# Factors of the two top low butterfly stages: broadcast loads in place of selection matmuls

## The edit

Stages 5 and 6 (`LOW - 2` and `LOW - 1`) no longer have SEL steps. Their factors are loaded straight into SBUF, each row of weights repeated over the partitions that use it, by six DMAs for up and six for down on SyncE's queue, issued at the step FT behind the loads of X and of the first keys. The pieces for partitions with an odd bit are loaded one element further on, so that one stride fits all. Four steps SELB (stage, up or down) multiply them on VectorE; each takes both operands from SBUF. The loads of the small tables shrink accordingly. Since a SELB counts 0.5 in the weaving and a SEL 6, the steps that remain are spread anew among the SM steps.

```diff
@@ plan
-    sel = [("SEL", k, u) for k in range(LOW) for u in range(1 if k < 5 else 2 if k == 5 else 4)]
+    sel = [("SEL", k, 0) for k in range(LOW - 2)] + [("SELB", k, w) for k in (LOW - 2, LOW - 1)
+                                                      for w in range(2)]
...
-    prep += [("KS", 0, 2), ("KS", 0, 3)] + sel[4:9]
+    prep += [("KS", 0, 2), ("KS", 0, 3)] + sel[4:5]
     dst = steps("DST", 0, NI)
     for k in range(NI // 2):
-        prep += [dst[k]] + sel[9 + k:10 + k]
-    prep += sel[9 + NI // 2:] + steps("DTR", 0, 2)
+        prep += [dst[k]] + sel[5 + k:6 + k]
+    prep += steps("DTR", 0, 2)
@@ buffers
+        wtop = {(LOW - 2, 0): On[:, 0:1024], (LOW - 2, 1): mp[:, :, :].rearrange("p b d -> p (b d)"),
+                (LOW - 1, 0): hT[:, 4:8, :].rearrange("p t n -> p (t n)"),
+                (LOW - 1, 1): Wu[:, :, :].rearrange("p c n -> p (c n)")}
@@ sync
-            load("select", esel, select_in)
-            for k in range(LOW):
+            load("select", esel, select_in[0:64, 0:2 * (LOW - 2), :])
+            for k in range(LOW - 2):
...
+            def load_wtop(k, w):
+
+                n = 4 << k
+                src = (up_w, dn_w)[w][k].rearrange("(t q u) a c -> q t (u a c)", t=NI, u=1 << k)
+                dst = wtop[(k, w)].rearrange("p (t m) -> p t m", t=NI)
+                rows_of = P >> (LOW - k)
+                for q in range(1 << (LOW - 1 - k)):
+                    for c in range(2):
+                        at = (2 * q + c) * rows_of
+                        sp.dma_start(dst[at:at + rows_of, :, 0:n - c],
+                                     src[q:q + 1, :, c:n].to_broadcast([rows_of, NI, n - c])
+                                     ).then_inc(loaded[f"wtop{w}"], 16)
...
                     wait_filled(sp, "FT", 0, 0, 0)
                     for w in range(2):
                         load_keys(w)
+                    wait_filled(sp, "WT", 0, 0, 0)
+                    wait_filled(sp, "WT", 0, 1, 0)
+                    for w in range(2):
+                        for k in (LOW - 2, LOW - 1):
+                            load_wtop(k, w)
@@ gpsimd, C1
-                    wait_filled(pool, "SEL", LOW - 1, 3, 0)
+                    wait_filled(pool, "SEL", LOW - 3, 0, 0)
@@ vector
+                elif name == "SELB":
+
+                    n = 1 << b
+                    src = chain_odd if b % 2 else chain_even
+                    dst = chain_even if b % 2 else chain_odd
+                    dve.wait_ge(loaded[f"wtop{i}"], 16 * 6)
+                    d = dst[:, i, 0:2 * NI * n].rearrange("p (t a u) -> p t a u", a=2, u=n)
+                    f = wtop[(b, i)].rearrange("p (t u a c) -> p t a u c", t=NI, a=2, c=2)
+                    s = src[:, i, 0:NI * n].rearrange("p (t u) -> p t u", u=n).unsqueeze(
+                        2).to_broadcast([P, NI, 2, n])
+                    dve.tensor_tensor(d, f[:, :, :, :, 0], s, ALU.mult).then_inc(chain_ready, 1)
+                    dve.wait_ge(chain_ready, 2 * (b - LOW + 2) + i + 1)
@@ tensor
-                        pe.wait_ge(loaded["wlow"], 16 * 2 * LOW)
+                        pe.wait_ge(loaded["wlow"], 16 * 2 * (LOW - 2))
...
-                    wait_drained(pe, "SEL", LOW - 1, 3, 0)
+                    pe.wait_ge(chain_ready, 4)
```

More of the change, by code:

```diff
@@ L274, in flamingo_block @@
         wlow = hT[:, :, :].rearrange("p t n -> p (t n)")
-        wlow6 = hT[64:65, :, :].rearrange("o t n -> o (t n)").rearrange("o (w t n) -> o w t n", w=2,
-                                                                        t=NI)
-        esel = Vs[1][0:65].rearrange("p t h c -> p (t h c)")[:, 0:2 * LOW * P].rearrange(
+        wtop = {(LOW - 2, 0): On[:, 0:1024], (LOW - 2, 1): mp[:, :, :].rearrange("p b d -> p (b d)"),
+                (LOW - 1, 0): hT[:, 4:8, :].rearrange("p t n -> p (t n)"),
+                (LOW - 1, 1): Wu[:, :, :].rearrange("p c n -> p (c n)")}
+        esel = Vs[1][0:64].rearrange("p t h c -> p (t h c)")[:, 0:2 * (LOW - 2) * P].rearrange(
             "p (s m) -> p s m", m=P)
@@ L290, in wlow_of @@
         def wlow_of(k):
-            if k == LOW - 1:
-                return wlow6
             n = 64 << k
@@ L299, in flamingo_block @@
                   ("ident", "w0", "w1", "w2", "w3", "rows", "cols", "cols2", "mask", "select", "wexp", "wcon", "wlow",
-                   "stage79", "gate", "ones0", "ones1")}
+                   "wtop0", "wtop1", "stage79", "gate", "ones0", "ones1")}
         x_loaded = [sem(f"x_loaded{b}") for b in range(NB)]
@@ L323, in flamingo_block @@
         down_top_staged, ones_ready = sem("down_top_staged"), sem("ones_ready")
-        tri_ready = sem("tri_ready")
+        tri_ready, chain_ready = sem("tri_ready"), sem("chain_ready")
         dve_step, pool_step = sem("dve_step"), sem("pool_step")
@@ L895, in _ @@
                     pw = bank("SEL", b, i, 0)
[L896 to L901, removed]
+                    parts = [(w, 0, NI, 16 * n * w) for w in range(2)]
                     for w, t0, nt, at in parts:
@@ L1049, in _ @@
                         pe.wait_ge(loaded["select"], 16)
-                        pe.wait_ge(loaded["wlow"], 16 * 2 * LOW)
+                        pe.wait_ge(loaded["wlow"], 16 * 2 * (LOW - 2))
                     dst = take(name, b, i, 0)
                     n = 1 << b
[L1053 to L1058, removed]
+                    parts = [(wlow_of(b)[:, w], 16 * n * w) for w in range(2)]
                     for src, at in parts:
@@ L1063, in _ @@
                             ins = pe.matmul(dst[:, at:at + 2 * nt * n],
-                                            esel[64 * (b == 6):64 * (b == 6) + (64 >> b),
-                                                 2 * b + bit, :], v[:, :, :, :, bit],
+                                            esel[0:64 >> b, 2 * b + bit, :], v[:, :, :, :, bit],
                                             start=(bit == 0), stop=(bit == 1))
```

## What the kernel has to compute

```python
x = x + tanh(g_xattn[0]) * xattn(layernorm(x), ctx_1024, ctx_1024, mask, ...)   # 4 x 512 x 256, 16 heads, causal
x = x + tanh(g_ffn[0]) * ffn(layernorm(x), ...)

def butterfly(y, weights, dim):          # dim 1024, 10 stages, weights (10, 512, 2, 2)
    for stage in range(weights.shape[0]):
        s = 2 ** stage
        nb = dim // (2 * s)
        yr = y.reshape(*lead, nb, 2, s)
        a, b = yr[..., 0, :], yr[..., 1, :]
        w = weights[stage].reshape(nb, s, 2, 2)
        na = w[..., 0, 0] * a + w[..., 0, 1] * b
        nb2 = w[..., 1, 0] * a + w[..., 1, 1] * b
        y = jnp.stack([na, nb2], axis=-2).reshape(*lead, dim)
    return y

# ffn: W_exp (256 -> 1024), butterfly up, gelu, butterfly down, W_con (1024 -> 256)
```

## Where the time went without the edit

| | |
|---|---|
| median of 3 runs | 553.84 us (552.21 to 553.9) |
| span of the profiled execution | 547.4 us |
| TensorE matmul busy | 436.0 us (80%) |
| VectorE busy | 273.2 us (50%) |
| ScalarE busy | 201.2 us (37%) |
| GpSimd busy | 160.2 us (29%) |
| moved by DMA | 34.54 MB, mean 63 GB/s |
| shares of the chain that ended last | PE 50%, DVE 19%, DMA 16%, ACT 6% |

### Profiler output for the unedited kernel

One profiled execution on the slowest core, in us unless ns is written; L12 is line 12 of the kernel. 1 busy time (PEld: TensorE's weight loads), 2 busy tenths in 40 slices (PEclk: granted clock), 3 DMA queues, 4 the chain that ended last, 5 costly groups with the idle time before them and its releaser, 6 DMA issues.

```text
span 547.4 us, 6316 instructions
## 1 busy us (share of the span) xinstructions
PE 436.0 (80%) x1990; PEld 232.8 (43%) x1990; DVE 273.2 (50%) x956; ACT 201.2 (37%) x332; POOL 160.2 (29%) x287
## 2 busy tenths in 40 slices
PE   4491889967767717878868888999897999878998
PEld 3270533234334402234433435565343565245646
DVE  3412767886595409863743883346389123001401
ACT  3212000007633313145626624545661447542230
POOL 9100396802121174411241251114234223110200
PEclk9857665557967778679879988999998999899999
DMA  8844574300021631001526000252500000000001
GB/s 216 178 110 117 96 170 179 147 1 2 29 72 55 107 88 43 3 2 56 109 70 135 19 3 13 68 112 82 107 9 2 13 20 10 1 4 17 19 2 38
DMA packets 22588, 34.54 MB, mean 63 GB/s; under 512 B 5265, under 2 KB 20053, under 8 KB 20506
## 3 DMA queue, kind: packets, MB, share of 16 engines
q1 hardware_dynamic: 21436, 33.04, 24.1%
q0 software_dynamic: 576, 0.59, 0.5%
q10 hardware_dynamic: 544, 0.52, 0.3%
HBM read 25.36 MB, written 8.39 MB: 62 GB/s over the span
## 4 chain that ended last, share of the span: by engine, by line
PE 50%; DVE 19%; DMA 16%; ACT 6%; SPq 4%; issue 3%; POOL 0%; ACTq 0%; DVEq 0%
PE ps_misc L1180 10%; DMA stack<-qk_parts 10%; PE ps_misc L1190 10%; DVE ps_sm L824 10%; PE ps_oacc L1153 6%; PE ps_misc L965 5%; PE ps_st L1134 4%; DMA stack<-in_L_ffn_W_exp_dram 4%; PE ps_misc L1063 3%; PE ps_misc L990 3%; PE ps_sm L1110 3%; DMA qk_parts<-qp 2%; ACT probs L664 2%; PE ps_misc L1170 2%; SPq L405 2%
## 5 line engine op out<-in xcount | busy, mean ns | idle before, releaser
L824 DVE CUSTOM_DVE_ANT_0 ps_sm<-ps_sm,tri 128x384 f32<-128x384 f32 (+3 forms) x256 | 117.1, 523 | 66.7 <-PE ps_sm L1110 65.9
L570 POOL TENSOR_SCALAR_AFFINE_SELECT probs<-probs 128x256 f32<-128x256 f32 (+1 forms) x160 | 59.3, 373 | 278.4 <-ACT probs L664 276.1
L664 ACT ACTIVATE probs<-ps_st 128x512 f32<-128x512 f32 x160 | 90.0, 598 | 95.5 <-PE ps_st L1134 94.2
L1110 PE MATMUL ps_sm<-stack 97*128 97x384 bf16 (+3 forms) x256 | 67.0, 362 | 48.7 <-DMA stack<-qk_parts 30.4
L1134 PE MATMUL ps_st<-stack 100*128 100x512 bf16 (+3 forms) x256 | 63.0, 335 | 12.1 <-ACT probs L664 11.4
L1110 PEld LDWEIGHTS ps_sm<-stack 97*128 97x128 bf16 x256 | 21.6, 108 | 101.6 <-DVE rowmax L824 45.0
L1180 PE MATMUL ps_misc<-xnT,Wu 128*128 128x512 f32 x128 | 58.6, 598 | 3.1 <-ACT hT L683 2.4
L1190 PE MATMUL ps_misc<-Wd,hT 128*128 128x256 f32 x256 | 57.9, 382 | 0.8 <-ACT hT L683 0.8
L1190 PEld LDWEIGHTS ps_misc<-Wd,hT 128*128 128x128 f32 x256 | 47.9, 190 | 10.6 <-issue 2.3
L1153 PE MATMUL ps_oacc<-probs,Vs 128*32 128x256 f32 (+3 forms) x512 | 50.4, 493 | 0.3
L1134 PEld LDWEIGHTS ps_st<-stack 100*128 100x128 bf16 x256 | 24.1, 107 | 43.1 <-ACT probs L664 21.2
(11 more groups left out here) (141 smaller groups left out, 570.2 us busy)
## 6 DMA issues: line engine op xcount, KB each, us to landing
stack<-qk_parts SPq DMA_DIRECT2D x16, 384.0 KB
stack<-qk_parts SPq DMA_DIRECT2D x16, 256.0 KB
probs<-in_ctx_dram SPq DMA_DIRECT2D x4, 1024.0 KB, 8.8
qk_parts<-kp SPq DMA_DIRECT2D x24, 128.0 KB
qk_parts<-qp SPq DMA_DIRECT2D x24, 128.0 KB
X<-in_x_dram SPq DMA_DIRECT2D x4, 512.0 KB, 21.0
ctxA<-in_ctx_dram SPq DMA_DIRECT2D x4, 512.0 KB, 9.5
stack<-qk_parts SPq DMA_DIRECT2D x16, 128.0 KB
```

The costliest lines, as they stand in the source:

```text
L570: pool.affine_select(out=v, in_=v, compare_op=ALU.is_ge, fill=0.0, base=0, pattern=[[0, nblk], [1, P]], channel_multiplier=-1).then_inc(ma ...
L664: act.activation(probs[:, T * (n % P_RING):T * (n % P_RING) + T], ST[n % ST_RING][:, :], ACT.Exp, scale=SCALE).then_inc(exp_done, 1)
L824: ins = dve.tensor_tensor_reduce(out=SM[n % SM_RING][:, at:at + w], in0=SM[n % SM_RING][:, at:at + w], in1=tri[:, T - w:T], scale=1.0, sca ...
L1110: ins = pe.matmul(SM[n % SM_RING][:, at:at + w], Qs[b % 2][0:KROWS + 1, hh, P * qt:P * qt + P], Ks[b % 2][0:KROWS + 1, hh, 0:w], start=Tru ...
```

## On the chip

Change in run time: +1.6%.

The changed kernel takes 558.2 us (median of 4 runs, 556.38 to 560.74), the kernel before 553.03 us (4 runs, 547.53 to 553.9); the ratio is 1.016, 95% interval 1.0111 to 1.0208. It is slower. The ratio leaves out runs in a slower state of the chip, so it differs from the quotient of the two medians (1.009). Measured a second time the ratio came out at 1.0168 (1.0089 to 1.0248).

The account below looks back on a forecast made before the run. From 82.5 us, when the second stack lands, the matmul chain and from 98 us VectorE bound the stretch to 120 us. Waits of 4.8 us go, about 2 us of stage 4 and 1 us wait come: net 2, 551.8 us, range 547.5 to 556.

Parts of the forecast that it names:

- about 4.8 us of VectorE's waits: VectorE's waits ahead of its product after 82.5 us, 3.11 and 1.72 us, on the path, were to go.
- that step's product: Product of stage 4, now after 82.5 us, was to cost VectorE about 2 us there.
- the loads land between 97 and 105 us: 12 broadcast loads, some 3.1 MB queued behind the keys from about 88 us, were to need 9 to 17 us.
- wait of about 1 us in the likeliest case: VectorE's expected wait for the factors, wanted near 99 us; it cut the net gain from about 3 to 2 us.
- the range that was counted with: DMA rate of 180 to 353 GB/s assumed for the broadcast loads.
- the end of the range: The latest landing forecast for the broadcast loads, 105 us.
- some 4.1 us as before: VectorE's products: six of 512 elements at 0.69 us become two of 512 and two of 1024, cost unchanged.
- the unlucky case: Slow loads, VectorE standing some 7 us before the products, late key sums: 557 us; slower had chance 0.24.
- the sum of the forecast: Net gain about 3 us if factors are in time, less a wait of about 1 us: net 2 us.
- The strongest way to the other side: Short pieces at 180 GB/s or less, VectorE standing some 7 us, late key sums, 557 us; slower had chance 0.24.

## Review

### Why the prediction was wrong

It was forecast that the kernel gets 2 us faster (551.8 us); it got slower, to 558.2 us. The main cause is the 3.1 MB of broadcast loads in the one queue of SyncE: with only one partition of each load moved, all else as in the changed kernel, it is back at the time of the kernel before (ratio 0.9986, against 1.0168 with all of the bytes). In the trace they cost by two ways of similar size. VectorE stands 6.9 us for its factors. And the keys behind them are summed 11 us later, at the time when VectorE works on `W_con`, which takes it 15.7 us in place of 10.6. With the loads put ahead of all others in the queue the ratio is 1.0105, with the last sums cut 1.0083, with the loads ahead and all sums cut 0.9888.

Point by point:

- That the selection matmuls go and with them about 4.8 us of VectorE's waits: only half of it held. Both waits went, but the matmuls of stage 4, which the new weaving moved behind the second stack, brought a wait of 2.42 us of their own. The prediction counted that step's product there (2 us forecast, 0.8 us measured), not its matmul.
- That the loads land between 97 and 105 us and VectorE wants them near 99 us: this held for the down loads, the last of which landed at 105.6 us, when VectorE had been ready for 5.58 us; for the up loads it was ready at 95.5 us and waited 1.30 us. The step that failed is the "wait of about 1 us in the likeliest case", which was 6.9 us. The rate is not the reason: it was 210 to 241 GB/s from 86 to 104 us, in the lower half of the range that was counted with. The two products that waited use the factors of stage 5 alone, and these had landed by 89.8 and 97.5 us. Each of them waited for the long pieces of stage 6, because one semaphore counts all six loads of a direction; so the end of the range was the case to count with. With a semaphore for each stage neither would have waited in this trace, and the last steps on `W_con` would have come some 7 us earlier, at about 104 us, ahead of the sums that begin at 109.5 us. That is an estimate from the landing times; no run shows it.
- That the products cost "some 4.1 us as before": they took 6.3 us. The 0.69 us for 512 elements were read from a product that reads its factors densely from PSUM; the new one reads them from SBUF in steps of 16 bytes. With dense reads the 1024-element product falls from 1.97 to 1.22 us and the kernel by 2.5 us.
- That late sums of keys matter only in the unlucky case: the sum of the forecast puts nothing down for them. They came 11 us late and cost by running beside VectorE. The strongest way to the other side, as the prediction had it, was a rate of 180 GB/s or less, 7 us of standing and late sums, with 557 us. The standing, the late sums and nearly the time came true, at a rate above 180 GB/s; what failed is their place as the unlikely case (slower had a chance of 0.24).

How the sums cost is read from one instruction: the last of the steps on `W_con` takes 0.48 us when GpSimd is idle and 2.56 us when it adds keys, and with the last sums cut it takes 0.47 us. GpSimd is held in turn: its last addition takes 2.22 us in place of 0.72. The Trainium skill, page "SBUF — State Buffer", section "Who interferes with whom", says that VectorE and GpSimd share a pair of SBUF ports under an exclusive lock that is held for a whole instruction, and that VectorE's operations with two SBUF inputs (against a GpSimd instruction that reads SBUF) and its two-port modes need it. The trace agrees: the steps on `W_con` are stretched by up to 2.1 us, while a score reduction of 512 elements, which reads PSUM and one mask, takes 0.70 us in the midst of GpSimd's additions and without them.

What stays open: how the 1.6% divide between the wait and the sums. The two single repairs give about 0.6 and 0.8%, with intervals that overlap that of the changed kernel, and together with the other sums 2.8%. They need not add up: with the loads put ahead all four sums come late, and the sums that were cut in the last case cost the kernel before something too.

### What to carry to other kernels

Before matmuls are replaced by loads, write down what stands in the same queue behind the loads, when each of these is needed, and what its consumer will run beside if it comes late: here 3 MB that filled an apparent gap of the DMA pushed GpSimd's sums onto VectorE's busiest stretch. A semaphore that counts a group of loads makes the first consumer wait for the last of them, so the landing to plan with is the group's end, or the group is to be split by consumer. And a product's price is taken from a row with the same access pattern, not only with the same number of elements.

### What the runs showed of the hardware

Reading fp32 factors from SBUF in steps of four elements costs VectorE 1.97 us for 1024 elements where dense reads take 1.22 us, with the other operand, the output and the shape alike. The Trainium skill, page "Advanced Engine Details and Errata", section "SBUF Cachelines", says that SBUF has lines of 16 bytes, that at least two hits on a line are needed for full performance, and that a different line at each access costs. The trace agrees: with a step of 16 bytes each read falls on another line than the one before, and the product takes 1.6 times as long as the dense one.

The smallest steps of VectorE are held by GpSimd's additions too: a subtraction of 32 x 128 values (L852) took 2.46 us in the kernel before, beside a sum of keys, and 0.28 us otherwise.
